# Value and output projections folded per head, stored in DRAM by token and read back packed

### Which function is being tuned?

```python
# x: (16, 128, 128)   ctx_1024: (16, 77, 128)   Wq, Wk, Wv: (128, 16, 64)   Wo: (16, 64, 128)
x = x + tanh(g_xattn[0]) * _L0_xattn_ref(_layernorm(x), ctx_1024, ctx_1024, Wq, Wk, Wv, Wo)

def _L0_xattn_ref(query_input, key_input, value_input, Wq, Wk, Wv, Wo):
    q = einsum('bsd,dhk->bshk', query_input, Wq) * depth ** -0.5
    k = einsum('bsd,dhk->bshk', key_input, Wk)
    v = einsum('bsd,dhk->bshk', value_input, Wv)
    logits = einsum('bthk,bfhk->bhft', k, q)
    weights = softmax(logits, axis=-1)
    ctx = einsum('bhft,bthk->bfhk', weights, v)
    return einsum('bfhk,hkd->bfd', ctx, Wo)
```

### What does the change do?

For each head the product `Wv Wo` (128x128) is computed on chip (16 heads, two in parallel rows of PE), and the context is multiplied with it: ten tiles of up to 128 tokens, each four matmuls of 512 columns, copied by ACT to a ring of three stages and written to DRAM as (token, head, 128). Nine tiles run between the heads of `keys`, the tenth in the ramp of the attention. The 77 x 8 rows of one batch and half the heads are read back five to a partition (124 partitions), four batches ahead. The probabilities are kept keys-major, (t, h), so that their 616 columns are turned as five strided transposes of 124 or 123 rows, and five matmuls per unit accumulate the projected result of a batch directly; the copies `oT` and the separate projection are gone. `keys` uses three banks in place of six, the layer norm of `x` runs between the heads, and the loops of the setup are unrolled.

```diff
+NCH = 5
+CHUNK_ROWS = [-(-(HALF - c) // NCH) for c in range(NCH)]
...
+        def value_tile(pe, i):
+            n = min(P, TOKENS - P * i)
+            for j in range(4):
+                r = 4 + 4 * i + j
+                ge(pe, S["vo_act"], max(r - 2, 4))
+                pe.matmul(bank[4 + r % 3][0:n, :], ctx_sb[:, P * i:P * i + n], wvo_h[:, 4 * j:4 * j + 4, :],
+                          start=True, stop=True).then_inc(S["vo_ps"], 1)
+
+        def value_tile_out(act, i, j):
...
+            if i >= STAGES:
+                act.wait_ge(S[f"vo_out{i % STAGES}"], stage_writes(i - STAGES))
+            nc.scalar.activation(vo_stage[0:n, i % STAGES, j // 2, 4 * (j % 2):4 * (j % 2) + 4, :], bank[4 + r % 3][0:n, :], ACT.Copy
+                                 ).then_inc(S["vo_act"], 1)
...
+            return flat_probs(u)[:, 0:HALF].rearrange("p (t k h) -> p k h t", k=2, h=GH)
...
             def turn_p(u):
                 pe.wait_ge(s["norm_ready"], u + 1)
+                chunks = flat_probs(u).rearrange("p (r c) -> p c r", c=NCH)
                 for q in range(2):
                     ge(pe, s["pT_ready"], 2 * u + q - 1)
-                    for h in range(GH):
-                        last = pe.transpose(b_pt[q][0:TK, P * h:P * h + P], pr[:, u % 3, GH * q + h, :], ident)
+                    for c in range(3 * q, min(3 * q + 3, NCH)):
+                        n = CHUNK_ROWS[c]
+                        last = pe.transpose(b_pt[q][0:n, P * (c - 3 * q):P * (c - 3 * q) + P],
+                                            chunks[:, c, 0:n], ident)
                     last.then_inc(s["pt_ps"], 1)
 
             def values(u):
                 b, g = u // 2, u % 2
                 pe.wait_ge(s["pT_ready"], 2 * u + 2)
-                ge(pe, s["oT_ready"], u)
-                for h in range(HH):
-                    r = 64 * (h % 2)
-                    last = pe.matmul(b_o[r:r + 64, P * (h // 2):P * (h // 2) + P], v0[0:TK, b, HH * g + h, :],
-                                     pT[0:TK, u % 2, h, :], start=True, stop=True)
+                if g == 0:
+                    pe.wait_ge(S[f"vo_in{b % 4}"], 64 * (b // 4) + 64)
+                    ge(pe, s["y_ready"], b)
+                for c, n in enumerate(CHUNK_ROWS):
+                    last = pe.matmul(m_y, pT[0:n, u % 2, c, :], vo_ring[0:n, b % 4, g, c, :],
+                                     start=(g == 0 and c == 0), stop=(g == 1 and c == NCH - 1))
                 last.then_inc(s["po_ps"], 1)
-
-            def project(b):
...
             def sums(u):
...
-                nc.vector.tensor_reduce(total[:, u % 2, :], pr[:, u % 3, :, :], AX, ALU.add).then_inc(s["sum_ready"], 1)
+                nc.vector.tensor_reduce(total[:, u % 2, :],
+                                        flat_probs(u)[:, 0:HALF].rearrange("p (t h) -> p h t", h=HH), AX, ALU.add).then_inc(s["sum_ready"], 1)
...
-            def o_out(u):
-                act.wait_ge(s["po_ps"], u + 1)
-                ge(act, s["y_ps"], u // 2)
-                nc.scalar.activation(oT[:, u % 2, :], b_o[:, :], ACT.Copy).then_inc(s["oT_ready"], 1)
...
             def normalise(u):
                 pool.wait_ge(s["rcp_ready"], u + 1)
-                g.tensor_tensor(pr[:, u % 3, :, :], pr[:, u % 3, :, :],
-                                rs[:, u % 2, :].unsqueeze(2).broadcast_to([P, HH, TK]),
+                p3 = flat_probs(u)[:, 0:HALF].rearrange("p (t h) -> p t h", h=HH)
+                g.tensor_tensor(p3, p3, rs[:, u % 2, :].unsqueeze(1).broadcast_to([P, TK, HH]),
                                 ALU.mult).then_inc(s["norm_ready"], 1)
...
+            def values_out(i):
+                n = min(P, TOKENS - P * i)
+                sp.wait_ge(S["vo_act"], 4 + 4 * i + 4)
+                sp.dma_start(vo_dram[:, P * i:P * i + n, :].rearrange("g t x -> t g x"),
+                             vo_stage[0:n, i % STAGES, :, :, :].rearrange("p g h d -> p g (h d)")
+                             ).then_inc(S[f"vo_out{i % STAGES}"], 16)
+
+            def values_in(b):
...
+                ge(sp, layers[0]["sem"]["po_ps"], 2 * (b - 4) + 2)
+                whole = HALF // NCH
+                for g in range(2):
+                    rows = vo_dram[g, TK * b:TK * b + TK, :].rearrange("t (h d) -> (t h) d", d=P)
+                    sp.dma_start(vo_ring[0:whole, b % 4, g, :, :],
+                                 rows[0:NCH * whole, :].rearrange("(p c) d -> p c d", c=NCH)
+                                 ).then_inc(S[f"vo_in{b % 4}"], 16)
...
+            for h in range(NH):
+                if h + 1 < NH:
+                    fold(h + 1, (h + 1) % 2)
+                keys(h, h % 2)
+                if h in (TILE_HEAD - 2, TILE_HEAD - 1):
+                    fold_values(h - TILE_HEAD + 2)
+                if 0 <= h - TILE_HEAD < V_TILES - 1:
+                    value_tile(pe, h - TILE_HEAD)
...
-            for b in range(NB):
-                for hf in range(2):
...
-                    pe.matmul(bank[n % 8][0:TK, :], ctx_sb[:, b * TK:(b + 1) * TK], wv0[:, hf * BANK:(hf + 1) * BANK],
-                              start=True, stop=True).then_inc(S["v_ps"], 1)
```

More of the change, by code:

```diff
@@ L41 @@
 KM_CHUNKS = [(0, 6), (6, 5), (11, 5)]
+TOKENS = NB * TK
+V_TILES = -(-TOKENS // P)
+HALF = (NH // 2) * TK
+NCH = 5
+CHUNK_ROWS = [-(-(HALF - c) // NCH) for c in range(NCH)]
+STAGES = 3
+TILE_HEAD = 4
 C_ID, C_TRI, C_KM, C_REV, C_IOTA, C_KEY, C_BLK, C_PI, C_ONES, C_EPS, C_HALF, C_3HALF, C_END = np.cumsum(
@@ L143, in program @@
         big_b = sb("big_b", [P, NB * NH * D0])
[L144 to L147, removed]
+        wvo = sb("wvo", [P, NH * P])
+        wvo_h = wvo[:, :].rearrange("p (h d) -> p h d", h=NH)
+        o = 0
+        vo_ring, o = part(big_b, o, (4, 2, NCH, P))
+        vo_stage, o = part(big_b, o, (STAGES, 2, NH // 2, P))
+        wkq, o = part(big_b, o, (NH // 2, 2, P))
+        wvT, o = part(big_b, o, (NH // 2, P))
+        wo0, o = part(big_b, o, (NH // 2, P))
+        assert o <= NB * NH * D0
         xn4T = wvo[:, :].rearrange("p (b t) -> p b t", b=NB)
@@ L280, in program, with km_bank, stage_writes @@
         b_pt, b_o, b_m = bank[4:6], bank[6], bank[7]
-        m_x, m_y, m_lg = b_m[:, 0:P], b_m[:, P:2 * P], 2 * P
+        m_x, m_y, m_lg = b_m[:, 0:P], b_o[:, 0:P], 2 * P
+        def km_bank(c):
+            return bank[(2, 3, 7)[c]]
+        def stage_writes(i):
+            return 16 * (i // STAGES + 1)
+        def value_tile(pe, i):
[6 more added lines that the diff above has]
+        def value_tile_out(act, i, j):
+            n, r = min(P, TOKENS - P * i), 4 + 4 * i + j
+            act.wait_ge(S["vo_ps"], r + 1)
+            if i >= STAGES:
+                act.wait_ge(S[f"vo_out{i % STAGES}"], stage_writes(i - STAGES))
+            nc.scalar.activation(vo_stage[0:n, i % STAGES, j // 2, 4 * (j % 2):4 * (j % 2) + 4, :], bank[4 + r % 3][0:n, :], ACT.Copy
+                                 ).then_inc(S["vo_act"], 1)
         def slots():
@@ L321, in values @@
                 pe.wait_ge(s["pT_ready"], 2 * u + 2)
-                ge(pe, s["oT_ready"], u)
-                for h in range(HH):
-                    r = 64 * (h % 2)
-                    last = pe.matmul(b_o[r:r + 64, P * (h // 2):P * (h // 2) + P], v0[0:TK, b, HH * g + h, :],
-                                     pT[0:TK, u % 2, h, :], start=True, stop=True)
-                last.then_inc(s["po_ps"], 1)
-            def project(b):
[L330 to L335, removed]
+                if g == 0:
[4 more added lines that the diff above has]
+                                     start=(g == 0 and c == 0), stop=(g == 1 and c == NCH - 1))
+                last.then_inc(s["po_ps"], 1)
             def turn_rows(b):
                 pe.wait_ge(s["rows_ready"], b + 1)
-                pe.wait_ge(s["y_ready"], min(b + 3, NB))
+                pe.wait_ge(s["xnT_ready"], min(b + 6, NB))
                 pe.transpose(m_x, xq[:, b % 2, :], ident).then_inc(s["rowsT_ps"], 1)
@@ L348, in attention0_pe @@
                 b = u // 2
+                if u == 0:
+                    pe.wait_ge(S["vo_act"], 4 + 4 * V_TILES)
                 if 0 <= u < NU:
                     turn_p(u)
[L351 to L355, removed]
+                if u % 2 == 0 and 0 <= b + 2 < NB:
+                    turn_x(b + 2)
                 if 0 <= u + 3 < NU:
                     scores(u + 3)
+                if u == -2:
+                    value_tile(pe, V_TILES - 1)
                 if u % 2 == 1 and 0 <= b - 3 < NB:
@@ L470, in attention0_act @@
                 b, even = u // 2, u % 2 == 0
+                if not even and 0 <= b - 1 < NB:
+                    y_out(b - 1)
                 if 0 <= u < NU:
@@ L475, in attention0_act @@
                     x_out(b + 2)
-                if not even and 0 <= b - 1 < NB:
-                    y_out(b - 1)
                 if not even and 0 <= b - 3 < NB:
                     rows_out(b - 3)
-                if 0 <= u - 1 < NU:
```

(138 more changed lines are left out.)

27 lines of the change are left out of this document (14 added, 13 removed).

### Where does the old version spend its time?

The page is one execution under the profiler, slowest core; times in us unless marked ns, Lnnn a source line. Parts: engine busy times, 40 slices in busy tenths (PEclk is TensorE's granted clock), DMA queues, the critical chain, the costliest instruction groups (busy, mean ns, idle before and its releaser), DMA issues.

```text
span 592.4 us, 12672 instructions
## 1 busy us (share of the span) xinstructions
PE 519.3 (88%) x4463; PEld 389.1 (66%) x4463; DVE 333.8 (56%) x754; ACT 233.0 (39%) x482; POOL 232.5 (39%) x469
## 2 busy tenths in 40 slices
PE   4999969999999983619999997999999958799988
PEld 2653337888888871417888865777777833478877
DVE  1778466677666726952223314577777534645565
ACT  1113335566656640304534411445444514432233
POOL 1000013654555446257463027866673442221111
PEclk9999988999999995857999998999999966999999
DMA  6150000000000001212644213323230000000001
GB/s 189 38 119 5 0 0 2 6 11 12 11 6 10 10 15 47 65 32 62 135 118 123 80 37 113 116 62 95 67 96 21 3 1 1 1 0 0 0 23 49
DMA packets 33029, 26.36 MB, mean 44 GB/s; under 512 B 4816, under 2 KB 29776, under 8 KB 32976
## 3 DMA queue, kind: packets, MB, share of 16 engines
q1 hardware_dynamic: 30672, 20.93, 12.5%
q0 software_dynamic: 2304, 4.72, 3.6%
HBM read 20.92 MB, written 4.72 MB: 43 GB/s over the span
## 4 chain that ended last, share of the span: by engine, by line
PE 61%; DVE 13%; issue 12%; POOL 7%; DMA 3%; ACT 3%; DVEq 0%; POOLq 0%; SPq 0%; ACTq 0%
PE bank L1383 6%; PE bank L307 6%; PE bank L316 5%; PE bank L1533 5%; PE bank L1401 5%; PE bank L325 5%; PE bank L1473 4%; PE bank L333 4%; PE bank L1464 3%; PE bank L1542 2%; PE bank L1495 2%; POOL vr L492 2%; DVE xq L692 2%; PE bank L574 2%; PE bank L583 1%
## 5 line engine op out<-in xcount | busy, mean ns | idle before, releaser
L508 POOL TENSOR_TENSOR pr<-pr,rs 128x616 f32<-128x616 f32 x32 | 38.9, 1215 | 128.8 <-DVE rs L394 128.8
L995 POOL DMA_INDIRECT big_b<-normalised_rows,idx_get x40 | 40.4, 1010 | 31.0 <-issue 17.4
L1078 ACT ACTIVATE big_b<-bank,fbr 128x320 f32<-128x320 f32 x64 | 33.1, 528 | 39.5 <-PE bank L1464 39.0
L838 POOL DMA_INDIRECT big_a<-expert_results,idx_tok x32 | 33.1, 1034 | 38.0 <-issue 38.0
L307 PE MATMUL bank<-big_a,xnT 128*128 128x308 f32 x128 | 40.6, 443 | 0.4 <-ACT xnT L440 0.4
L1464 PE MATMUL bank<-big_b 128*128 128x320 f32 x128 | 38.6, 458 | 1.1 <-DVE big_b L1244 1.1
L1128 DVE COPY big_a<-bank 128x385 f32 (+3 forms) x48 | 28.1, 586 | 20.0 <-PE bank L1383 18.5
L1473 PE MATMUL bank<-big_b 128*128 128x128 f32 x320 | 37.9, 278 | 1.1 <-ACT big_b L1078 0.6
L1473 PEld LDWEIGHTS bank<-big_b 128*128 128x128 f32 x320 | 36.3, 192 | 3.3 <-ACT big_b L1078 3.3
L1383 PE MATMUL bank<-ctx_sb,m_sb 128*128 128x385 f32 (+1 forms) x96 | 37.9, 534 | 0.0
L376 DVE TENSOR_REDUCE nmx<-bank 128x8 f32<-128x616 f32 x32 | 25.5, 796 | 21.5 <-PE bank L307 20.6
(11 more groups left out here) (226 smaller groups left out, 1116.5 us busy)
## 6 DMA issues: line engine op xcount, KB each, us to landing
big_b<-fc SPq DMA_DIRECT2D x8, 256.0 KB, 3.1
big_b<-pj SPq DMA_DIRECT2D x8, 256.0 KB, 4.0
expert_results<-big_b SPq DMA_DIRECT2D x8, 256.0 KB, 2.4
big_b<-wg SPq DMA_DIRECT2D x4, 512.0 KB
big_b<-wu SPq DMA_DIRECT2D x4, 512.0 KB
big_b<-wd SPq DMA_DIRECT2D x8, 256.0 KB
pT<-w0kq SPq DMA_DIRECT2D x16, 64.0 KB, 2.2
normalised_rows<-xq SPq DMA_DIRECT2D x16, 64.0 KB, 1.5
```

The lines of the kernel that those rows point to most:

```text
L508: g.tensor_tensor(pr[:, u % 3, :, :], pr[:, u % 3, :, :], rs[:, u % 2, :].unsqueeze(2).broadcast_to([P, HH, TK]), ALU.mult).then_inc(s["no ...
L838: pool.indirect_dma_start(yt[:, b % 4, k, :], None, y_dram, bass.IndirectOffsetOnAxis(ap=idx_tok[:, n:n + 1], axis=0), bounds_check=E0 * C ...
L995: pool.indirect_dma_start(xe[:, e % 2, t, :], None, xn_dram, bass.IndirectOffsetOnAxis(ap=idx_get[:, n:n + 1], axis=0), bounds_check=NB * ...
```

### What were the times without the change?

| | |
|---|---|
| median of 3 runs | 595.84 us (595.82 to 614.68) |
| profiled execution, its own time | 594.22 us |
| span of its profile | 592.4 us, granted clock 0.94 |
| busy: PE, PEld, DVE, ACT, POOL | 519.3, 389.1, 333.8, 233.0, 232.5 us |
| DMA moved | 26.36 MB, 44 GB/s on the mean |

### What did the forecast say?

The prediction took PE to bound the attention before and DVE after, at 7.0 us a batch. 595.8 - 18 (attention) - 2.5 (tail) + 5 (setup) gives 580 us, range 568 to 602.

### Did it help?

Slower: a run takes 3.6% more time than it did.

The change is slower: 624.12 us median (612.92 to 630.2, 4 runs) against 595.83 us (595.48 to 614.68, 4 runs). Some executions are granted a lower clock and take longer, so the ratio, 1.0355 with a 95% interval of 1.0198 to 1.0512, compares the fast ones alone, two of the change (612.92 and 620.79 us) and three of the kernel before. The loss is clear of the noise; whether it is over 2% is not settled. The profiled execution took 630.2 us, with a span of 628.2 us. Behind the attention it was granted a clock of 0.84 where the profile of before has 0.93, so the two profiles are compared up to the end of the attention only. In the start of the attention, from 90 to 120 us, the clock was 0.83 against 0.97.

The account below looks back on a forecast made before the run.

Parts of the forecast that it names:

- TensorE bounds the attention before, and the change takes about 2 us a batch from it: Attention: matmuls fill the chain of waits, 8.24 us a batch; after the change PE needs about 6.2 us.
- VectorE then holds the unit at about 3.5 us: Attention: DVE's own loop, 4.12 - 0.6 us a unit, becomes the bound; about 18 us less over some 15 batches.
- The risk: Attention: 32-byte steps double sums and subtraction, about 620 us; half of that, 600; any penalty one chance in four.
- One value tile fits the idle ramp of the attention: Start of the attention: one of the ten value tiles fits the idle ramp, leaving setup about +5 us.
- The DRAM traffic should mostly stay behind TensorE: Value rows through DRAM: about 10 MB out and 10 MB in, mostly hidden behind PE.
- Setup +5 us: Setup: value matmuls grow from 27.7 to 34.6 us, head folds add 2 to 3, one tile fits the ramp; about +5.
- The tail gives 2.5 us back: Tail of the attention: the last projection and copy go, about 2.5 us less.

### Why was the prediction wrong?

The main cause of the slower kernel is the keys-major layout of the probabilities. The sums and the subtraction of the maxima on VectorE now step 32 bytes from element to element and took 1.27 us each where they took 0.79, 0.96 us more in every one of 32 units. Both are links of the serial chain (maxima, subtraction, exponentials, sums) that sets the pace once TensorE has less to do. So the attention took 150.8 us in place of 141.7 (about 3 us of this is a value tile, told below), and nothing paid for a setup that grew by 8.2 us. With VectorE's steps undone, and POOL's normalisation laid out to match, the attention took 143.1 us and the kernel 1.0095 (1.0048 to 1.0142) of the time before. A second limit, the reads of the values from DRAM, held it then. (The value rows kept their order in this kernel and in the others with steps undone, so these show the time only.)

Point by point:

- *TensorE bounds the attention before, and the change takes about 2 us a batch from it.* Right in direction: TensorE began to wait, and with only the transposes' own strides taken away, 6 us of its busy time in a stretch of 60 could go without moving the stage (150.7 against 150.8 us). The forecast priced five strided transposes at the old rate, 0.64 us a unit; their weight loads took 0.31 us (0.19 with a unit step) where the smaller old ones took 0.15, and the five about 1.15 us a unit. This was off the path.
- *VectorE then holds the unit at about 3.5 us.* This step failed. It took VectorE's old loop for the new one although the change rewrites the layout that two of its four instructions for a unit walk through; the unit took 4.31 us on the mean. The risk was named, with 620 us for a doubling of the two instructions and 600 us for half of that. The size found (1.6 times) lies between, where the kernel took 612.92 us at its fastest. What was wrong was to hold it at one chance in four and leave it out of the sum. The old loop itself was priced well: with all steps undone and the reads split, a unit took 3.4 us. The Trainium skill's "SBUF — State Buffer" (The DMA port swizzle) says that accesses which go on to a new 16-byte line each time pay a penalty; the trace agrees, with 0.48 us on 616 elements for the reading sums and the same for the writing subtraction.
- *One value tile fits the idle ramp of the attention.* This failed too. ACT copied the tile ahead of the exponentials of the second unit, and the interval between the first two sums was 7.20 us where the next was 4.26, about 2.9 us lost (2.3 us, 5.60 against 3.33, in the kernel with all steps undone and the reads split, at a granted clock of 1.00 in place of 0.83).
- *The DRAM traffic should mostly stay behind TensorE.* In the change as it stands the reads did stay hidden, behind VectorE: splitting each read into 112 and 11 partitions gave nothing there (151.5 us). At the pace that was forecast they would not have. The value reads of 123 partitions moved at 72 to 79 GB/s with 0.19 of the DMA engines busy, so a batch's 630 KB took 8.4 us where the forecast batch was 7.0. With all strided accesses gone and the reads left alone, the attention took 140.6 us and VectorE waited for the row writes queued behind them; with the reads split as well it took 117.5 us. The Trainium skill's "DMA: Bandwidth & Descriptors" (Why a DMA increments its semaphore by 16 and not by 1) says that a transfer uses the largest number of engines, 16 at most, that divides the slowest dimension on both sides; for 123 that is three, and 3 / 16 = 0.19 is the share in the trace.
- *Setup +5 us.* It was +8.2: nine value tiles (30.9 us) and two folds (2.2) in place of 26.2 us of value projection make +6.9, and the rest of the setup took about 1.3 us more. The forecast's own terms, 34.6 us and 2 to 3 for the folds less 27.7 and one tile, come to about 6.
- *The tail gives 2.5 us back.* It gave 2.8.

That the forecast of 580 us fits the kernel with all steps undone and the reads split (577.57 us at its fastest, 0.972 of the time before, 0.961 to 0.983) is in part luck: its attention gained 24.2 us where 18 was forecast, and its setup cost 8.4 us where 5 was. What the change costs beyond the 14.5 us found up to the routing, 17.4 us between the fastest executions, is not settled. The routing and all behind it took 359.7 us in the profile of before, and 360.1 and 356.9 us in two variants of the change (transposes with a unit step; maxima ahead of the sums) at about the same granted clock (0.935 to 0.940 over the whole execution), so no run shows that the change slows that part.

### What carries over to other kernels?

A new layout is priced at every instruction that walks through it, not only at the one it was made for: before counting on an engine's old loop, look at the byte step of each operand that the change rewrites, and put what it may cost into the sum. When the first bound is lifted, work out the next two as well, the transfers by rate and by how their partition count splits over the DMA engines. Two limits that lie close together (8.6 and 8.4 us a batch here) have to be lifted together: of the 33 us that both gave, one alone gave 10 and the other none.

### What did the hardware show that was not expected?

- The reads of 123 partitions of 2,560 bytes each ran at about 75 GB/s; the same rows as 112 and 11 partitions reached up to 238 GB/s in slices of 1.75 us with that change alone.
- The step matters on both engines on which it was tried: VectorE's read and write of 616 elements at 32 bytes, 1.6 times as long; TensorE's weight load at 20 bytes, 308 against 186 ns. POOL's normalisation went from 1.22 to 1.50 us although its probabilities lie next to each other in both layouts; in the change the reciprocals are repeated along the outer dimension instead of the inner one.
- In the change, as in the kernel before, the last VectorE instruction of the attention took 6.90 us in place of 0.34 while POOL cleared 8,192 columns; the Trainium skill's "SBUF — State Buffer" (SBUF: two separate sides) tells of a port pair that one of the two engines holds for a whole instruction, and the trace agrees (timeline of after: start us, us, what):

```profile
240.17 6.92 POOL L1045 MEMSET big_a<- 128x8192 f32 x1
240.27 6.90 DVE L444 TENSOR_SCALAR xq<-xr,mv,vr 128x128 f32<-128x128 f32 x1 [2.17 <-POOL vr L532]
```
